# Twelve units of VectorE's additions, loop or straight code, in a two-layer graph network

## The diff under test

`over_units` gets an argument with which it writes out units 0 to 11 as straight code. VectorE alone uses it; ScalarE and TensorE keep the loop. In VectorE's units 3 to 11 the unit's number is then a constant, and with it the place of each word and the value of each wait; the columns of the additions are still computed in registers from the words loaded.

```diff
-        def over_units(eng, unit, middle, before=BEFORE):
+        def over_units(eng, unit, middle, before=BEFORE, unrolled=False):
-            for u in range(BANKS):
-                unit(u, u, False)
-            with eng.Fori(1, BEFORE // BANKS) as r:
-                for c in range(BANKS):
-                    unit(eng.snap(r * BANKS + c), c, True)
+            for u in range(BEFORE if unrolled else BANKS):
+                unit(u, u % BANKS, u >= BANKS)
+            if not unrolled:
+                with eng.Fori(1, BEFORE // BANKS) as r:
+                    for c in range(BANKS):
+                        unit(eng.snap(r * BANKS + c), c, True)
             for u in range(BEFORE, UNITS):
                 if u == before:
                     middle()
...
-                    over_units(dve, unit, middle)
+                    over_units(dve, unit, middle, unrolled=True)
```

## The program it belongs to

```python
h = jnp.maximum(_layernorm(x, axis=-1), 0.0)
x = x + _L0_gnn_ref(h, edge_index, edge_attr_4, edge_attr_32, ...)   # edge-weighted layer
h = jnp.maximum(_layernorm(x, axis=-1), 0.0)
# _L1_gnn_ref, twice _sage_conv, with a relu between:
def _mean_aggregate(x, src, dst, num_nodes):
    summed = jax.ops.segment_sum(x[src], dst, num_segments=num_nodes)
    deg = jax.ops.segment_sum(jnp.ones((src.shape[0],), x.dtype), dst, num_segments=num_nodes)
    return summed / jnp.maximum(deg, 1.0)[:, None]
def _sage_conv(x, src, dst, W_l, b, W_r):
    agg = _mean_aggregate(x, src, dst, x.shape[0])
    return agg @ W_l + b + x @ W_r
```

## Where the time went without the edit

| | |
|---|---|
| median of three runs | 989.02 us (985.1 to 991.38) |
| profiled execution, its own time | 986.4 us |
| span of its profile | 984.7 us |
| mean granted TensorE clock | 0.813 of full speed |
| busy: TensorE, VectorE, ScalarE, GpSimd | 65%, 73%, 63%, 56% |
| chain that ended last: VectorE, issue, VectorE's sequencer | 45%, 22%, 17% |

### Profiler output for the unedited kernel

How to read it: one execution, slowest core, us unless ns; L and a number is a source line. 1 busy time by engine, 2 the same in 40 slices (tenths; PEclk the granted TensorE clock), 3 DMA queues, 4 the chain that set the end, 5 groups by cost and what they waited for, 6 DMA issues and landing times.

```text
span 984.7 us, 19174 instructions
## 1 busy us (share of the span) xinstructions
PE 642.6 (65%) x3836; PEld 401.7 (41%) x3837; DVE 719.0 (73%) x1942; ACT 622.2 (63%) x1470; POOL 548.0 (56%) x568
## 2 busy tenths in 40 slices
PE   2877788767778877668788777556536177554402
PEld 1644444434444444345444456334315053333402
DVE  5499999999999999999999997732233453223235
ACT  2278788787788787787788533596633129966200
POOL 2577777777777777777777773377100026750000
PEclk9579888999899899998898985786666568967565
DMA  3111111111111111111111110200000001000000
GB/s 108 27 26 26 24 26 25 22 25 25 22 26 25 22 25 25 22 26 25 22 25 28 26 23 5 70 14 14 4 0 1 1 5 23 14 10 0 2 0 17
DMA packets 27943, 21.12 MB, mean 21 GB/s; under 512 B 12490, under 2 KB 26965, under 8 KB 27800
## 3 DMA queue, kind: packets, MB, share of 16 engines
q0 software_dynamic: 16800, 8.64, 5.3%
q1 hardware_dynamic: 9724, 10.17, 4.1%
q10 hardware_dynamic: 1372, 1.82, 0.7%
HBM read 18.96 MB, written 1.61 MB: 21 GB/s over the span
## 4 chain that ended last, share of the span: by engine, by line
DVE 45%; issue 22%; DVEq 17%; PE 10%; ACT 4%; DMA 1%; ACTq 0%; SPq 0%
DVE column_hot L1127 9%; DVE prod L1093 9%; DVE prod L1091 6%; DVEq L1202 5%; DVEq L1228 4%; ACT piece L690 3%; DVE acc L1228 3%; DVE acc_odd L1228 3%; DVE msg L1103 2%; PE psum L867 2%; DVEq L1213 2%; DVE dprod L1065 2%; DVE prod L1089 2%; DVE acc L1058 2%; DVE factors L1074 1%
## 5 line engine op out<-in xcount | busy, mean ns | idle before, releaser
L500 POOL DMA_INDIRECT gath<-table,src_slot x425 | 436.8, 1028 | 154.9 <-issue 125.6
L690 ACT CAST piece<-adjacency 128x1300 bf16 (+1 forms) x150 | 178.3, 1271 | 44.0 <-PE psum L867 43.9
L867 PE MATMUL psum<-piece,parts 125*128 125x260 bf16 x750 | 134.7, 348 | 88.4 <-DVE acc L1228 56.9
L1103 DVE TENSOR_REDUCE msg<-prod 125x240 f32<-125x1920 f32 x85 | 181.8, 2139 | 1.0
L1228 DVE TENSOR_TENSOR acc<-acc,psum 96x20 f32 (+3 forms) x272 | 45.6, 168 | 172.9 <-PE psum L867 80.6
L642 ACT CAST adjacency<-psum 128x500 f32 (+3 forms) x225 | 114.2, 507 | 78.3 <-PE psum L811 78.2
L811 PE MATMUL psum<-column_hot,row_hot 125*128 125x500 bf16 (+1 forms) x375 | 123.1, 397 | 55.5 <-ACT adjacency L642 53.4
L797 PE MATMUL psum<-w,hid 64*125 64x256 f32 x850 | 155.3, 402 | 0.0
L867 PEld LDWEIGHTS psum<-piece,parts 125*128 125x128 bf16 x750 | 85.8, 122 | 136.4 <-ACT piece L690 43.4
L824 PE MATMUL psum<-hot,msg 125*96 125x48 f32 x850 | 95.7, 264 | 68.6 <-DVE acc L1058 43.2
L528 POOL DMA_INDIRECT batch_rows<-table,batch_src x100 | 94.4, 944 | 60.0 <-issue 29.9
(11 more groups left out here) (150 smaller groups left out, 627.9 us busy)
## 6 DMA issues: line engine op xcount, KB each, us to landing
gath<-table,src_slot POOLq DMA_INDIRECT x425
ef<-in_ef_t_dram SPq DMA_DIRECT2D x85, 46.9 KB
ef<-in_ef_t_dram SPq DMA_DIRECT2D x85, 31.2 KB
batch_rows<-table,batch_src POOLq DMA_INDIRECT x100, 2.3
table<-h ACTq DMA_DIRECT2D x3, 390.6 KB
inv_deg<-inv_row SPq DMA_DIRECT2D x1, 1171.9 KB, 7.0
sh_all<-in_sh_dram SPq DMA_DIRECT2D x1, 830.1 KB
x<-in_x_dram SPq DMA_DIRECT2D x1, 390.6 KB
```

The lines of the kernel that those rows point to most:

```text
L500: pool.indirect_dma_start(out=gath[r][:, t, :], out_offset=None, in_=tables[0], in_offset=bass.IndirectOffsetOnAxis(ap=src_slot[r][:, t:t ...
L690: nc.scalar.copy(piece[p][:, :, :], adjacency[:, bass.ds(u * UNIT, UNIT), p * PIECE * CW: (p + 1) * PIECE * CW]).then_inc(act_pieces[ph - ...
L867: last = nc.tensor.matmul(applied_ps[c], parts[:, p * PIECE + b, :], piece[p][0:TILE, :, b * CW:(b + 1) * CW], start=(p == 0 and b == 0), ...
L1103: vec.tensor_reduce(msg[s][:, :, 0:SUMS].rearrange("p t (c o) -> p c t o", c=PATHS), prod[:, :, :, :, :], AX_X, ALU.add).then_inc(products ...
```

## Measured

New time over old: 0.968, so faster.

The changed kernel takes 955.89 us in the median of four runs (955.41 to 957.04), the kernel before 987.06 us in the four runs that now stand for it (985.08 to 991.38). The ratio is 0.968, with a 95% interval of 0.9642 to 0.9719: 31 us less. The profiled spans are 954.4 us and 984.7 us, 30.3 us apart.

A forecast was written before the change was run, and what follows sets the result against it. VectorE was taken to bound the kernel. Nine units at 7.4 us gain 13.8 and 14.0 us in the two stages, unit 11's additions 0.8 us in each: 29 us off 989.0 gives 960 us, range 953 to 970 us.

The forecast's parts named there:

- VectorE sets the pace of the units: In the loop VectorE carries units one after another at 8.9 us each; ScalarE, at 5.9 us, is not the next limit.
- The price of a written-out unit: VectorE's units 3 to 11 at 7.4 us each, from units 13 and 14; gains 13.8 us in stage 1, 14.0 in stage 2.
- Unit 11's own additions: VectorE's additions in the loop's last unit shrink from 5.0 us to 4.0 to 4.4 us, 0.8 us in each stage.
- The way to slower: Nine VectorE units in a row drain instruction supply: six 0.39 us pauses each, 9.5 us a unit, 1000 us; slower 0.02.

## Looking back

### Why the prediction was right

**The main cause.** VectorE sets the pace, and it carried each of the loop's 18 units (nine in either of two stages; a unit is 15 small additions out of one PSUM bank) in 8.9 us, because in the loop the values of the semaphore waits and the places of the words that hold the columns are computed in registers, between additions that take 0.17 us each. Written out they are constants and a unit takes 7.37 us. With straight code and constant waits alone the kernel took 965.81 us, with straight code and constant word places alone 977.29 us, and with straight code and neither 986.95 us, each against 985.51 us for the loop. So some 20 us of the 31 us come from the waits, 8 to 10 us from the word places, and in sum none from the loop's disappearance.

**VectorE sets the pace of the units: right.** The prediction read it from ScalarE, which needs 5.9 us for a unit when nothing holds it, against 8.9 us on VectorE. After the change ScalarE still waits ahead of its units in stage 1 (0.92 and 1.73 us ahead of two of them) and takes 5.98 us for one, and TensorE still waits 20.6 us for VectorE's additions over nine units. In stage 2 TensorE's matmuls wait for ScalarE as well (12.5 us, and 9.9 us for VectorE), yet VectorE's nine units take 66.38 us there and 66.36 us in stage 1. The time saved on VectorE (30.45 us in the units) came off the end (30.3 us between the spans).

**The price of a written-out unit: right, with some luck.** It was taken from the last three units, written out already before: 7.57 us with a pause of VectorE inside it, 7.18 us without, 7.4 us as the mean. Measured: 66.36 and 66.38 us for nine units, 7.37 us each. For the nine units the prediction had 13.8 and 14.0 us in the two stages; 14.05 and 14.23 us were measured. Luck is in the weight of the pause: one unit with it and one without cannot show how often it comes. It came once in 1.85 units, near enough to one in two.

**Unit 11's own additions: right in kind, a little small.** Unit 11 is the last of the loop. For its additions, behind the nine intervals counted above, 0.8 us less a stage was predicted, 1.02 and 1.15 us were measured (5.00 and 5.13 us became 3.98 us). The forecast had left room for a pause in these additions; there was none.

**The sum.** 29 us and 960 us were predicted; 30.3 us between the two profiled spans and 31.2 us between the medians were measured, 955.89 us. Of the 4 us between forecast and time, the terms above account for 1 us, and 0.4 us went when their sum, 29.4 us, was rounded to 29. The rest, about 3 us, is that the forecast subtracted from a median of 989.0 us, which with another run of the same kernel was 987.06 us, and that the medians differ by 0.9 us more than the profiled executions.

**What the prediction did not take apart.** It compared whole units and left open which of loop, waits and places the 1.5 us a unit were. An engineer who had read "straight code is faster than a loop" out of the result would have been wrong here: straight code with the unit's number in a register took 986.95 us, the loop 985.51 us, and from unit 3 to unit 11 of stage 1 the one took 72.63 us, the other 72.52 us. The loop's jump back is not free: before the change VectorE is idle longer ahead of units 6 and 9, the first of a round, than ahead of the unit behind them, as the first additions of units 6, 7 and 9 in stage 2 show:

```profile
868.87 0.17 DVE L1228 TENSOR_TENSOR acc<-acc,psum 96x20 f32 x1 [4.24 <-PE psum L867]
...
877.68 0.17 DVE L1228 TENSOR_TENSOR acc<-acc,psum 96x20 f32 x1 [3.82 <-PE psum L867]
...
895.93 0.17 DVE L1228 TENSOR_TENSOR acc<-acc,psum 96x20 f32 x1 [4.18 <-PE psum L867]
```

That is 0.4 us a round. But the straight code with the number in a register has six pauses of 0.35 us in its nine units of a stage, and in the loop's second and third rounds the pauses inside the additions are of some 0.12 us (5.11 instead of 4.99 us of additions); the two about cancel. The Trainium skill's page "Runtime: NRT & Kernel Launch" says under "Instruction fetch mechanics" that a taken branch whose target is outside the window of loaded instructions makes the engine wait for them, and names this as a reason to unroll. Whether the 0.4 us are such a wait no run here shows; taking the jump away gained nothing.

**The way to slower: it did not come.** The prediction feared that nine units in a row would run out of instructions several times a unit, at 9.5 us a unit and 1000 us in all. The changed kernel has pauses inside its additions, but single ones, as VectorE's timeline of stage 1 shows (the additions that follow a pause, with 0.40 to 0.48 us of idle time):

```profile
664.03 0.16 DVE L1229 TENSOR_TENSOR acc<-acc,psum 96x12 f32 x1 [0.48 <-DVE acc_odd L1229]
...
677.66 0.17 DVE L1229 TENSOR_TENSOR acc<-acc,psum 96x20 f32 x1 [0.47 <-DVE acc_odd L1229]
...
691.28 0.17 DVE L1229 TENSOR_TENSOR acc<-acc,psum 96x20 f32 x1 [0.40 <-DVE acc_odd L1229]
...
704.97 0.17 DVE L1229 TENSOR_TENSOR acc<-acc,psum 96x12 f32 x1 [0.48 <-DVE acc_odd L1229]
```

They stand 13.6 to 13.7 us apart, one in 1.85 units, and each makes a unit 0.35 us longer (4.32 us of additions instead of 3.97 us). Spread over 1.85 units that is the 0.2 us a unit that the mean of 7.18 and 7.57 us had in it.

### What to carry to other kernels

Where an engine issues many short instructions, count its register instructions as well as its work: a unit here had 15 additions of 0.17 us, 2.5 us of work in 8.9 us of time. Make wait values and addresses constants before thinking about the loop as such; writing a loop out helps only by what becomes constant. The best price for a written-out body is one that stands written out already elsewhere in the same trace, with its pauses in the mean, and the ceiling of the gain is the next engine's own pace, here ScalarE's 5.9 us a unit against 7.4 us.

### What the runs showed of the hardware

- A register instruction of VectorE between these short additions cost 78 ns in full. The program's listing has 13 more of them among a unit's additions when the waits are computed (66 instructions instead of 53), and the additions took 4.99 us instead of 3.97 us: 1.02 / 13 us. In the word loads five more instructions cost 0.52 us (3.73 us ahead of a unit instead of 3.21 us), 0.10 us each.
- The pauses go by instructions, not by time. A written-out unit of the changed kernel has 71 instructions on VectorE's list, one with the unit's number in a register 90. Counted on these lists, the additions that follow a pause in stage 1 are numbers 1,093, 1,220, 1,347 and 1,475 of the changed kernel, and 1,091, 1,347, 1,475, 1,603 and 1,731 of the straight code with the number in a register: the same places to within two instructions, and 127, 128 or 256 apart, while pauses 127 or 128 instructions apart are 11.97 to 14.13 us apart in time. That they are the engine's wait for its next instructions is argued from this regularity and was not tried by itself. The Trainium skill, "Runtime: NRT & Kernel Launch", section "Instruction fetch mechanics", has instructions arrive in blocks of 256; the interval seen here is half of that.
